# Where a state-space block's small transposes, its x activation, its input statistics and its last decay exponent stand in each slot

## The chip, the cores and the metric

The kernel runs on one core of a Trainium2 chip. The metric is the device time of one execution in microseconds. Before the change, three runs took 1,309.08, 1,309.32 and 1,306.95 us, a median of 1,309.08 us. The core's engines are TensorE (PE, its weight loads PEld), VectorE (DVE), ScalarE (ACT), GpSimd (POOL) and SyncE (SP, which issues most transfers). Each runs its own list of instructions in the order written, and they wait for one another by semaphores.

## The reference, cut to what matters

The input is 16 sequences of 256 tokens with 256 features, float32. Two blocks follow one another, each as x = x + layernorm(block(layernorm(x))).

```
proj = u @ W_in.T                          # to xBC (x, B, C), z and A_log
A    = -softplus(A_log)
xBC  = silu(conv_b + sum over 4 taps of shifted xBC * conv_w)
x, B, C = split(xBC)                       # 32 heads: x 8 wide, B and C 64 wide
per chunk of 128 tokens and head:
  L      = exp(segsum(A)), causal
  Y_diag = (C B^T * L) x
  states = B^T (exp(A_cs[last] - A_cs) * x)      # carried into the next chunk
  Y_off  = exp(A_cs) * (C states)
y = Y_diag + Y_off + D * x
out = rmsnorm(y * silu(z)) * rms_w @ W_out.T
```

The second block sends every token through two experts (gelu and relu, 256 to 512 to 256) and keeps the one that a gate chooses. The change touches the first block only.

## The kernel before, in words

The first block runs in 8 passes of two sequences each (512 tokens), the second block after it. A pass has 32 slots, n = 0 to 31, written out in the same order on every engine. In slot n:

- TensorE projects one tile of 128 channels into one of two banks (`project`, L505, six matmuls at L490 in split float32). It may write a bank once VectorE has read its last tap of the tile two back. Slots 0 and 1 project a tile of x beside one of B or C.
- ScalarE writes the newest of the four taps with its bias (`newest_tap`, L796, tile `bc`, or `xT` for x). VectorE adds the other three (`taps`, L1196), in the order: last tap of the tile before, first of this tile, product of a head, second of this tile.
- In the slots with n % 8 = 1 and 2 ScalarE applies silu to two pairs of B and C tiles in place (`silu_pairs`, L805), in slot 9 also to x (`silu_x`, L810), in slot 18 to z. Silu and exp each need a table load.
- One head is mixed: TensorE's scores of two heads in every odd slot (`scores`, L594, `p_g`), the exponents of its decay (`decay_exponents`, L580, one bank `p_d`), exp on ScalarE (`decays`, L834), the causal mask on GpSimd (L964), the product of both on VectorE (`mix`, L1202). Exponents run two to four slots ahead of the product (table `LEAD`): one each in the slots with n % 8 = 3 to 6, two in those with 7 and 0. The last of a slot is its late head, which `heads_and_octets` (L693) issues.
- Every four slots a quad of mixed heads is multiplied with x (`mix_quad`, L610, `p_y`).

Beside these stand small jobs that share two banks `p_t` in turn: a job takes the bank of the job two before it in the list `slot_jobs` (L52), and waits until that one has been read. Eight heads make an octet, whose jobs follow each other over five slots, counted by v from 0 in slots with n % 8 = 2: B transposes BT (L631, v = 0 and 1, copied out to `b_tok` by ScalarE in the slot after, L837), chunk states ST (L647, v = 2), their transposes SX (L656, v = 3, copied to `states` by VectorE, L1184) and y from the state YO (L668, v = 4). The last octet of a pass runs in slots 2 to 6 of the next one. Other jobs are x's transposes XD (L558, slot 10) and XT (L564, slots 14 and 30), the cumulative sums (L531, L537, slots 4 and 5), transposes YH, YT and the output projection OP of the pass before (YT1 in slot 18, OP1 in slot 20), and the transposes XH of the next pass's input (L502).

The statistics of the next pass's input (`norm_stats`, L1102) stand on VectorE in slots 24 and 25, their variance in slot 26; GpSimd takes the power in slot 27 and normalises in slots 28 and 29.

Of the kernel before, what the change touches and what calls it, by code (L numbers as in the profile page):

```python
# [22 lines left out]
QUADS, QH, QT = 4, 8, 8  # L23
# [28 lines left out]
def slot_jobs(n, first):  # L52
    jobs = ["XH0+", "XH1+"] if n == SLOTS - 1 else [f"ZA{c}" for c in za_blocks(n)]
    q, v, tag = octet_of(n)
    if not (tag and first):
        if v in (0, 1):
            jobs.append(f"BT{q}{v}{tag}")
        if v in (2, 3):
            jobs.append(f"{'ST' if v == 2 else 'SX'}{q}{tag}")
    if n == NEXT:  # L60
        jobs.append("XD")
    if n in X_TOKENS:
        jobs.append(f"XT{X_TOKENS.index(n)}")
    if v == 4 and not (tag and first):
        jobs.append(f"YO{q}{tag}")
    if n == 13 and not first:
        jobs.append("YH1-")
    if n == 29:
        jobs.append("YH0")
    if n in (4, 5):  # L70
        jobs.append("CST" if n == 4 else "CSK")
    if n in (7, 23):
        jobs.append(f"EC{n // HALF}")
    if not first and n in OUT_JOBS:
        jobs.append(OUT_JOBS[n])
    return jobs
# [89 lines left out]
def mamba_block(nc, w_hi, w_lo, u_in, xh_hi, xh_lo, w_up, w_down, u, w_tiles, w_za, z_bias, conv_w, conv_b, d_skip, rms_w, w_out, mats, pick, marks, cs_dram, x1_dram):  # L166


    with ExitStack() as ctx:
# [27 lines left out]
        b_tok = sb("b_tok", [P, 2, TOK])  # L197
# [136 lines left out]
        def late_heads(n, i):  # L334
            return [head for head in decay_heads(n, i)[-1:] if head[0] < PAIRS]
# [150 lines left out]
        def _(pe):  # L486
# [206 lines left out]
            def heads_and_octets(n, i):  # L693

                if n % QH:
                    for head in early_heads(n, i):
                        decay_exponents(*head)
                now = heads_at(n, i)
                if now and now[0] < PAIRS and now[1] % 2 == 0:
                    scores(*now)  # L700
                for head in late_heads(n, i):
                    decay_exponents(*head)
                if i < PAIRS:
                    for c in za_blocks(n)[1:]:
                        project_za(i, c)
                ii, q, v, tag = octet(n, i)
                if v in (0, 1):
                    b_transposes(ii, q, v, i, tag)
                if v == 2:
                    chunk_states(ii, q, i, tag)  # L710
                if v == 3:
                    state_transposes(ii, q, i, tag)
                if n == NEXT and i < PAIRS:
                    early_transposes(i)
                if n in X_TOKENS:
                    x_transposes(i, X_TOKENS.index(n))
                if v == 4:
                    y_from_state(ii, q, i, tag)

            def one_pass(i):  # L720
                first = i == 0
# [53 lines left out]
        def _(act):  # L775
# [60 lines left out]
            def copy_out(dst, t):  # L836
                nc.scalar.activation(dst, t, ACT.Copy).then_inc(s_tdone["act"], 1)  # L837

            def take(name, i):
                act.wait_ge(s_tfull, job(name, i) + 1)  # L840
                return p_t[bank(name, i)]
# [32 lines left out]
            def take_octet(n, i):  # L874

                ii, q, v, tag = octet(n - 1, i)
                if v in (0, 1):
                    copy_out(b_tok[:, v], take(f"BT{q}{v}{tag}", i)[:])
                if v == 2:
                    copy_out(st_x[:], take(f"ST{q}{tag}", i)[:, 0:2 * P])  # L880

# [7 lines left out]
            def one_pass(i):  # L889
                first = i == 0  # L890
                for n in range(SLOTS):
                    for head in last_heads(n, i) + (early_heads(n, i) if n % QH == 0 else []):
                        decays(*head)
                    if n == 3:
                        softplus(i)
                    take_octet(n, i)
                    if n == NEXT + 1:
                        take_early_x(i)
                    if n - 1 in X_TOKENS:
                        take_x(i, X_TOKENS.index(n - 1))  # L900
                    if n == 6:
                        take_cs_beyond(i)
                    if n in (8, 24):
                        take_off(i, n // HALF)
                    if n < XT:
                        newest_tap(i, 2 * n)
                    newest_tap(i, seq(n), n)
                    for head in early_heads(n, i) if n % QH else []:
                        decays(*head)
                    if n % QT in (1, 2):  # L910
                        q, h = (n // QT - 1) % QUADS, n % QT - 1
                        if n > QT or not first:
                            silu_pairs(i if n > QT else i - 1, q, h)
                        if n == QT + 1:
                            silu_x(i)
                        if n == 2 * QT + 2:
                            silu_z(i)
                    if not first and n == 2 * QT:
                        squares(i - 1)
# [143 lines left out]
        def _(dve):  # L1063
# [219 lines left out]
            def one_pass(i):  # L1283
                first = i == 0
                for n in range(SLOTS):
                    now = heads_at(n, i)
                    if n == 0 and not first:
                        taps(i - 1, TILES - 1, 0)
                    if n == 0 and now:
                        mix(*now)  # L1290
                    takes(n, i)
                    m = seq(n)
                    if n < XT:
                        if n:
                            taps(i, m - 2, 0)
                        taps(i, m - 1, 2)
                        taps(i, m - 1, 1)
                    taps(i, m - 1, 0)
                    if n == SLOTS - 1:
                        take_norm(i)  # L1300
                    taps(i, m, 2)
                    if n and now:
                        mix(*now)
                    taps(i, m, 1)
                    if n == 3:
                        softplus_sum(i)
                    if n == 12 and not first:
                        take_y_half(i - 1, 1, i)
                    if n == 28:
                        take_y_half(i, 0, i)  # L1310
                    if not first:
                        if n in (19, 22):
                            out_stats(i - 1, i, (n - 19) // 3)
                        if n == 22:
                            mean_squares(i - 1)
                            out_variance(i - 1)
                    if n in (24, 25):
                        norm_stats(i + 1, (0, 1) if n == 24 else (2, 3))
                    if n == 26:
                        norm_variance(i + 1)  # L1320

            def experts_lo(name, count):
# [486 lines left out]
```

## Time and profile before

| what | value |
|---|---|
| median of three runs | 1,309.08 us |
| profiled execution | 1,308.07 us |
| its span in the trace | 1,306.3 us |
| mean granted TensorE clock | 0.968 of full speed |
| busy TensorE, VectorE, ScalarE, GpSimd | 1,148.9, 1,036.1, 781.5, 482.6 us |

The span runs from the first to the last instruction of the trace; 1.8 us of the execution lie around it. The eight passes follow one another from 17.5 us to about 1,021 us, each some 125.4 us long; the expert block ends the program. Busy times overlap, and matmul durations include a pipeline that the next matmul fills, so TensorE's busy share is more than its share of useful time. Idle time before an instruction stands in brackets, with the engine and line whose semaphore came last.

### The profile page before, as it was taken

The page shows a single profiled execution, that of the slowest core. Times are in us where ns is not written, and L with a number is a line of the kernel's source. Part 1 is how long each engine was busy: PE and PEld are TensorE (multiplying, and loading weights), DVE is VectorE, ACT ScalarE, POOL GpSimd, SP SyncE. Part 2 cuts the span into 40 slices and gives each one's busy share as a digit, 9 for nine tenths or more (in the row PEclk, how much of TensorE's full clock was granted, in tenths as well). Part 3 has the DMA queues.
Part 4 walks back from the last instruction along what each step waited for, and adds up shares of the span by engine and source line. Part 5 has one row for each costly group of instructions (what it writes and reads, how often), then busy time and mean ns, then how long its engine had stood idle before and what let it go on. Part 6 is the DMA issues. An engine that isn't in the chain of part 4 may idle for free. (4 is left out here: it accounts for less than half of the span.)

```text
span 1306.3 us, 26508 instructions
## 1 busy us (share of the span) xinstructions
PE 1148.9 (88%) x10328; PEld 894.4 (68%) x10328; DVE 1036.1 (79%) x1927; ACT 781.5 (60%) x1158; POOL 482.6 (37%) x553
## 2 busy tenths in 40 slices
PE   2789989989998999899989998999899739999995
PEld 2566767666766676667766675767676538999995
DVE  6878889888898889888978997899798643676563
ACT  3477567666666666666667756765676604554452
POOL 2032223613261326033513431342236323567766
PEclk9899999999999999999999999999999858999998
DMA  7000000000010001000100010010000202112211
GB/s 231 8 2 3 18 9 18 20 16 9 18 34 4 6 19 34 7 3 19 34 10 1 18 35 9 1 36 17 9 19 18 98 8 67 49 49 82 65 33 49
DMA packets 33708, 38.65 MB, mean 30 GB/s; under 512 B 2709, under 2 KB 32181, under 8 KB 33073
## 3 DMA queue, kind: packets, MB, share of 16 engines
q1 hardware_dynamic: 33152, 35.92, 8.8%
q0 software_dynamic: 432, 1.05, 0.5%
q8 instruction: 82, 1.34, 0.4%
q14 instruction: 42, 0.34, 0.1%
HBM read 28.83 MB, written 9.18 MB: 29 GB/s over the span
## 5 line engine op out<-in xcount | busy, mean ns | idle before, releaser
L1196 DVE SCALAR_TENSOR_TENSOR bc<-p_proj,cw,bc 128x510 f32<-128x510 f32 (+2 forms) x768 | 560.0, 739 | 127.8 <-ACT bc L796 121.6
L964 POOL TENSOR_SCALAR_AFFINE_SELECT decay<-decay 128x512 f32<-128x512 f32 x256 | 162.3, 635 | 604.8 <-ACT decay L834 604.7
L796 ACT ACTIVATE bc<-p_proj,cb,cw 128x512 f32<-128x512 f32 x256 | 198.5, 775 | 250.9 <-PE p_proj L490 250.4
L490 PE MATMUL p_proj<-xh_hi,w_hi 128*128 128x512 f32 x544 | 243.3, 447 | 32.0 <-DVE bc L1196 21.1
L490 PE MATMUL p_proj<-xh_hi,w_lo 128*128 128x512 f32 x544 | 217.4, 400 | 0.0
L490 PE MATMUL p_proj<-xh_lo,w_hi 128*128 128x512 f32 x544 | 216.9, 399 | 0.0
L834 ACT ACTIVATE decay<-p_d 128x512 f32<-128x512 f32 x256 | 151.9, 593 | 68.8 <-PE p_d L580 68.5
L1202 DVE TENSOR_TENSOR decay<-p_g,decay 128x512 f32<-128x512 f32 x256 | 174.0, 680 | 8.5 <-PE p_g L594 8.5
L594 PE MATMUL p_g<-bc 64*128 64x128 f32 x2048 | 152.2, 286 | 16.8 <-DVE decay L1202 16.5
L594 PEld LDWEIGHTS p_g<-bc 64*128 64x128 f32 x2048 | 128.5, 189 | 52.3 <-issue 48.6
L490 PEld LDWEIGHTS p_proj<-xh_hi,w_hi 128*128 128x128 f32 x544 | 103.9, 191 | 79.6 <-DVE bc L1196 32.7
L805 ACT ACTIVATE bc<-bc 128x1024 f32<-128x1024 f32 x128 | 127.9, 1048 | 0.4
L490 PEld LDWEIGHTS p_proj<-xh_hi,w_lo 128*128 128x128 f32 x544 | 104.3, 192 | 24.5
L580 PE MATMUL p_d<-d_mov,d_stat 46*128 46x128 bf16 x1024 | 100.2, 218 | 21.6 <-ACT decay L834 21.3
L580 PEld LDWEIGHTS p_d<-d_mov,d_stat 46*128 46x128 bf16 x1024 | 62.4, 94 | 77.9 <-issue 46.5
L490 PEld LDWEIGHTS p_proj<-xh_lo,w_hi 128*128 128x128 f32 x544 | 105.0, 193 | 12.6
L1690 DVE TENSOR_TENSOR h_lo<-hid,h_hi 128x512 fp32r<-128x512 f32 x64 | 48.6, 759 | 37.9 <-ACT h_hi L1582 37.8
L1491 PE MATMUL p_dn<-w_hi,h_hi 128*128 128x256 f32 x256 | 73.2, 286 | 0.0
L1491 PE MATMUL p_dn<-w_hi,h_lo 128*128 128x256 f32 x256 | 72.6, 284 | 0.0
L610 PE MATMUL p_y<-decay,x_pad 128*32 128x128 f32 x2048 | 70.0, 278 | 2.7 <-DVE decay L1202 2.7
L1491 PE MATMUL p_dn<-w_lo,h_hi 128*128 128x256 f32 x256 | 72.4, 283 | 0.0
L1491 PE MATMUL p_up<-xh_hi,w_hi 128*128 128x512 f32 x128 | 54.0, 422 | 13.7 <-DVEq L1745 13.7
(161 smaller groups left out, 1987.5 us busy)
## 6 DMA issues: line engine op xcount, KB each, us to landing
x_in<-u SPq DMA_DIRECT2D x9, 512.0 KB, 3.9
bc<-w_tiles SPq DMA_DIRECT2D x4, 1088.0 KB, 11.4
z_raw<-u SPq DMA_DIRECT2D x8, 512.0 KB, 4.1
x_dram<-u_norm SPq DMA_DIRECT2D x8, 512.0 KB, 3.0
x_in<-x_dram SPq DMA_DIRECT2D x8, 512.0 KB, 4.0
x_res<-x_dram SPq DMA_DIRECT2D x8, 512.0 KB, 4.6
out<-y SPq DMA_DIRECT2D x8, 512.0 KB, 3.0
d_mov<-cs_dram SPq DMA_DIRECT2D x64, 12.0 KB
```

Source lines behind the costliest of these rows:

```text
L490: r = nc.tensor.matmul(out, x, y, start=(k == 0 and m == 0), stop=(last and m == 2))
L580: r = nc.tensor.matmul(p_d[:, c * P:(c + 1) * P], d_stat[rows, q, c * P:(c + 1) * P], d_mov[rows, q % 2, k // 2, c * P:(c + 1) * P], start ...
L594: r = nc.tensor.matmul(p_g[e][:, c * P:(c + 1) * P], bc[rows, tb, c * P:(c + 1) * P], bc[rows, tb + 1, c * P:(c + 1) * P], start=True, sto ...
L610: r = nc.tensor.matmul(p_y[32 * k:32 * (k + 1), c * P:(c + 1) * P], x_pad[:, at:at + 32], decay[:, (QUAD * t + k) % NL, c * P:(c + 1) * P] ...
L796: nc.scalar.activation(dst, p_proj[m % 2][:], ACT.Identity, bias=cb[:, m:m + 1], scale=cw[:, m, TAPS - 1:TAPS]).then_inc(s_tap3, 1)
L805: nc.scalar.activation(v, v, ACT.Silu).then_inc(s_silu, 1)
L834: nc.scalar.activation(decay[:, g % NL], p_d[:], ACT.Exp).then_inc(s_exp, 1)
L964: pool.affine_select(out=v, in_=v, compare_op=ALU.is_ge, fill=0.0, base=0, pattern=[[0, NBC], [1, P]], channel_multiplier=-1).then_inc(s_m ...
L1196: nc.vector.scalar_tensor_tensor(out=d3[:, :, shift:], in0=src[:, :, :SEQ - shift], scalar=cw[:, m, w:w + 1], in1=d3[:, :, shift:], op0=AL ...
L1202: nc.vector.tensor_tensor(decay[:, g % NL], p_g[g % 2][:], decay[:, g % NL], ALU.mult).then_inc(s_m, 1)
L1491: r = nc.tensor.matmul(out_, x, y, start=(first and m == 0), stop=(last and m == 2))
L1690: nc.vector.tensor_tensor(h_lo[:, m], hid[:, m % 2], h_hi[:, m].bitcast(F32), ALU.subtract).then_inc(f_hlo, 1)
```

## The change

Four things move; no instruction is added or removed. The two B transposes of an octet stand in one slot (v = 1), and so do the two copies behind them on ScalarE, one slot later. In slot 9 x is activated ahead of the pairs of B and C. The late head's exponents stand behind the slot's small jobs instead of ahead of them. The statistics of the next input move to slots 7, 11 and 23.

```diff
@@ slot_jobs
-        if v in (0, 1):
-            jobs.append(f"BT{q}{v}{tag}")
+        if v == 1:
+            jobs += [f"BT{q}0{tag}", f"BT{q}1{tag}"]
@@ heads_and_octets (TensorE)
-                for head in late_heads(n, i):
-                    decay_exponents(*head)
                 if i < PAIRS:
                     for c in za_blocks(n)[1:]:
                         project_za(i, c)
                 ii, q, v, tag = octet(n, i)
-                if v in (0, 1):
-                    b_transposes(ii, q, v, i, tag)
+                if v == 1:
+                    for h in range(2):
+                        b_transposes(ii, q, h, i, tag)
...
                 if v == 4:
                     y_from_state(ii, q, i, tag)
+                for head in late_heads(n, i):
+                    decay_exponents(*head)
@@ take_octet (ScalarE)
-                if v in (0, 1):
-                    copy_out(b_tok[:, v], take(f"BT{q}{v}{tag}", i)[:])
+                if v == 1:
+                    for h in range(2):
+                        copy_out(b_tok[:, h], take(f"BT{q}{h}{tag}", i)[:])
@@ one_pass (ScalarE)
+                        if n == QT + 1:
+                            silu_x(i)
                         if n > QT or not first:
                             silu_pairs(i if n > QT else i - 1, q, h)
-                        if n == QT + 1:
-                            silu_x(i)
@@ one_pass (VectorE)
-                    if n in (24, 25):
-                        norm_stats(i + 1, (0, 1) if n == 24 else (2, 3))
-                    if n == 26:
+                    if n in (7, 11):
+                        norm_stats(i + 1, (0, 1) if n == 7 else (2, 3))
+                    if n == 23:
                         norm_variance(i + 1)
```

TensorE at the end of slot 11 of the second pass, before: scores, exponent, the octet's second B transpose, quad (its first B transpose stands in slot 10, ahead of L558).

```order
L490 MATMUL p_proj<-xh_hi,w_lo 128x512
L594 MATMUL p_g<-bc 128x128 x8
L580 MATMUL p_d<-d_mov,d_stat 128x128 x4
L631 MATMUL p_t<-mats_sb,bc 128x128 x4
L610 MATMUL p_y<-decay,x_pad 32x128 x16
```

The same place after:

```order
L490 MATMUL p_proj<-xh_hi,w_lo 128x512
L594 MATMUL p_g<-bc 128x128 x8
L631 MATMUL p_t<-mats_sb,bc 128x128 x8
L580 MATMUL p_d<-d_mov,d_stat 128x128 x4
L610 MATMUL p_y<-decay,x_pad 32x128 x16
```

Both B transposes stand between the scores and the exponent, which has moved behind them.

TensorE at the end of slot 14, the difference: L564 is the transpose of x, L668 y from the state.

```order
 L490 MATMUL p_proj<-xh_hi,w_lo 128x512
-L580 MATMUL p_d<-d_mov,d_stat 128x128 x4
 L564 MATMUL p_t<-mats_sb,xT 128x128 x4
 L668 MATMUL p_t<-bc,states 64x128 x8
+L580 MATMUL p_d<-d_mov,d_stat 128x128 x4
 L490 MATMUL p_proj<-xh_hi,w_hi 128x512
```

The exponent goes from ahead of the two small jobs to behind them; slots 6, 22 and 30 change in the same way.

VectorE in slots 24 and 25 of the second pass, before: L1196 are the taps, L1202 the products, L1102 the statistics.

```order
L1196 SCALAR_TENSOR_TENSOR bc<-p_proj,cw,bc 128x2x254
L1102 BN_STATS stats<-x_in 128x6 x2
L1196 SCALAR_TENSOR_TENSOR bc<-p_proj,cw,bc 128x2x253
L1196 SCALAR_TENSOR_TENSOR bc<-p_proj,cw,bc 128x2x255
L1202 TENSOR_TENSOR decay<-p_g,decay 128x512
```

After, with the variance at the end of slot 23 and slot 24 behind it:

```order
L1198 SCALAR_TENSOR_TENSOR bc<-p_proj,cw,bc 128x2x254
L1110 BN_AGGR mv<-stats 128x2 x4
L1112 TENSOR_SCALAR ve<-mv 128x4
L1198 SCALAR_TENSOR_TENSOR bc<-p_proj,cw,bc 128x2x253
L1198 SCALAR_TENSOR_TENSOR bc<-p_proj,cw,bc 128x2x255
L1204 TENSOR_TENSOR decay<-p_g,decay 128x512
```

The statistics no longer stand between slot 24's second tap and its last; the variance now stands at that place in slot 23.

## Rows read from the trace of the kernel before

**Rows 1.** The page: busy us, share of the span, instructions.

```profile
PE 1148.9 (88%) x10328; PEld 894.4 (68%) x10328; DVE 1036.1 (79%) x1927; ACT 781.5 (60%) x1158; POOL 482.6 (37%) x553
```

**Rows 2.** Windows: length, busy us of PE, PEld, DVE, ACT, POOL, clock, DMA.

```profile
393.90:519.30 125.40, 114.57 (x1118) 85.57 (x1115) 108.91 (x194) 82.67 (x122) 41.64 (x54) 1.00 0.06 16
519.30:644.90 125.60, 115.83 (x1115) 86.49 (x1114) 108.95 (x194) 82.76 (x122) 41.52 (x54) 0.99 0.05 16
...
413.29:419.09 5.80, 3.46 (x39) 2.51 (x35) 3.70 (x7) 5.64 (x10) 0.88 (x2) 1.00 0.01 3
538.60:545.70 7.10, 4.76 (x40) 3.33 (x35) 4.85 (x8) 5.78 (x10) 1.29 (x2) 0.81 0.00 0
```

**Rows 3.** Waits: who waited for whom, us in total, times, longest.

```profile
ACT bc L796 <- PE p_proj L490: 250.4, 177, 3.5
...
PE p_t L631 <- ACT bc L805: 21.7, 31, 1.7
```

**Rows 4.** Timeline, fourth pass, slots 10 to 12: start, us, engine, line, idle before.

```profile
439.93 0.63 PE L631 MATMUL p_t<-mats_sb,bc 128*128 128x128 f32 x4 [0.89 <-ACT bc L805]
...
440.64 0.76 ACT L796 ACTIVATE bc<-p_proj,cb,cw 128x512 f32<-128x512 f32 x1
...
442.10 0.68 DVE L1202 TENSOR_TENSOR decay<-p_g,decay 128x512 f32<-128x512 f32 x1
...
442.93 1.16 PE L594 MATMUL p_g<-bc 64*128 64x128 f32 x16
443.89 0.39 PE L580 MATMUL p_d<-d_mov,d_stat 46*128 46x128 bf16 x4
444.21 0.66 PE L631 MATMUL p_t<-mats_sb,bc 128*128 128x128 f32 x4
444.80 1.08 PE L610 MATMUL p_y<-decay,x_pad 128*32 128x128 f32 x32
...
447.56 0.78 ACT L796 ACTIVATE bc<-p_proj,cb,cw 128x512 f32<-128x512 f32 x1 [0.23 <-PE p_proj L490]
```

**Rows 5.** Timeline, fourth pass, slot 6.

```profile
425.01 0.39 PE L580 MATMUL p_d<-d_mov,d_stat 46*128 46x128 bf16 x4
...
425.20 0.44 DVE L1184 COPY states<-p_t 64x64 f32<-64x64 f32 x2
...
425.79 1.09 PE L668 MATMUL p_t<-bc,states 128*64 128x128 f32 x16 [0.39 <-DVE states L1184]
```

**Rows 6.** Timeline, fourth pass, slots 14 and 22.

```profile
453.95 0.66 PE L564 MATMUL p_t<-mats_sb,xT 128*128 128x128 f32 x4 [0.17 <-DVE states L1184]
...
483.70 0.45 DVE L1184 COPY states<-p_t 64x64 f32<-64x64 f32 x2
...
484.29 1.09 PE L668 MATMUL p_t<-bc,states 128*64 128x128 f32 x16
```

**Rows 7.** Timeline, fourth pass, slot 19.

```profile
472.98 0.69 DVE L1128 TENSOR_TENSOR yT_lo<-p_t,yT_hi 128x512 fp32r<-128x512 f32 x1
...
474.28 1.08 PE L610 MATMUL p_y<-decay,x_pad 128*32 128x128 f32 x32
```

**Rows 8.** Timeline, fourth pass, slots 24 to 27.

```profile
494.98 0.74 DVE L1102 BATCH_NORM_STATS2 stats<-x_in 128x6 f32<-128x256 f32 x2
495.64 1.38 DVE L1196 SCALAR_TENSOR_TENSOR bc<-p_proj,cw,bc 128x506 f32<-128x506 f32 x2
...
496.42 0.50 PE L490 MATMUL p_proj<-xh_hi,w_hi 128*128 128x512 f32 x1 [0.70 <-DVE bc L1196]
...
498.19 0.76 ACT L796 ACTIVATE bc<-p_proj,cb,cw 128x512 f32<-128x512 f32 x1
...
501.24 1.16 PE L594 MATMUL p_g<-bc 64*128 64x128 f32 x16
```

**Rows 9.** Timeline, fourth pass, slot 8, and the fifth's first projections.

```profile
434.57 0.75 DVE L1196 SCALAR_TENSOR_TENSOR bc<-p_proj,cw,bc 128x510 f32<-128x510 f32 x1 [2.39 <-ACT bc L796]
...
521.89 0.50 PE L490 MATMUL p_proj<-xh_hi,w_hi 128*128 128x512 f32 x1 [0.16 <-DVE bc L1196]
```

## The prediction

> **What bounds the kernel now.** I read the page's busy line first: TensorE 88%, VectorE 79%, ScalarE 60% [rows 1]. No engine is full, so a sum of busy times decides nothing. The windows come next: a pass takes 125.40 us or, where the granted clock fell for a while, 125.60 [rows 2]. Eight passes are 1,003 us of the 1,306.3 us span; the rest is the start, the tail and the expert block, whose instructions the diff leaves alone. The list of waits shows what the change aims at: TensorE stood 21.7 us in 31 places before B transposes until ScalarE had activated B (0.70 us each), and ScalarE in turn stood 250.4 us for projections [rows 3]. So the chain changes hands. I followed it in the timeline of the fourth pass (slot 0 begins at 393.9 us): in the slots that hold the silus (n % 8 = 1, 2 and the two after) ScalarE is full, 5.64 of 5.80 us in one of them [rows 2], and everything follows it; in the others VectorE waits for ScalarE's tap, 2.39 us in slot 8 [rows 9], and ScalarE for the projection, so TensorE sets the pace. A wait is worth something only if what stands behind it is not held by the same engine.
>
> **First part: both B transposes in slot n % 8 = 3, x activated first.** Take slots 9 to 12. The first transpose waits 0.89 us at 439.93 [rows 4]. Without it the projection of slot 11 starts earlier, but the scores of slot 11 wait for the product of slot 10, which is done at 442.10 + 0.68 = 442.78. That product needs slot 10's first tap, which ScalarE starts at 440.64 behind its silus [rows 4]. Silu of x and of the first pairs only change places, so 440.64 stays, and so does 442.93 for the scores. The gain ends there. Behind the scores stood 443.89 to 444.80, a decay exponent (0.32) and one B transpose (0.59 with the start of what follows) [rows 4]. Now there are two transposes and the exponent. What one more costs is not shown back to back: more than 0.32, the exponent with its four bf16 matmuls, less than 0.59; I take 0.45, and 0.4 for the loss, as a part of the 0.59 was the start of the quad, which stays. The transpose has moved out of a stall that nothing was held up by into a stretch that TensorE sets: in slot 12 ScalarE's tap waits 0.23 us for the projection [rows 4], and with the first copy out of b_tok behind slot 11's tap instead of ahead of it, it waits longer. So slots 9 to 12 lose about 0.4 us. Could it be a gain? Only if the tap of slot 10 came earlier, and nothing ahead of it changes; bounds 0.2 to 0.6.
>
> Slots 1 to 4: ScalarE, full in slot 4 [rows 2], has the same instructions up to slot 4's tap, in another order; the chunk states wait for its second copy at the same moment. I count 0.
>
> Slots 17 to 20: the second transpose now takes its bank from job YT1, two jobs back, instead of from the first. VectorE frees YT1 with yT_lo at 472.98 + 0.69 = 473.67 [rows 7], as before, since its order here is tied to ScalarE's tap. So the second transpose cannot start before 473.7. It takes 0.45, then the moved exponent 0.32: the quad that started at 474.28 starts at about 474.53 [rows 7]. Loss 0.25, bounds 0 to 0.35.
>
> **Second part: the slot's last exponent behind the small jobs.** Its work is the same, 0.32 us. But in slots 6, 14, 22 and 30 it covered a wait. In slot 6 it ran at 425.01; VectorE's copies of the states end at 425.20 + 0.44 = 425.64, and the job y_from_state behind it still waited 0.39 us, to 425.79 [rows 5]. Moved behind that job, it leaves TensorE idle until the same 425.79 and is then paid in full: next projection 0.32 later. VectorE does not come sooner; it reaches these copies without waiting. Slots 14 (0.17 us of wait already, for the same copies) and 22 (copies end 484.15, job at 484.29) are alike [rows 6]. Slot 30 has slot 14's pattern, but there the next pass's second projection waits 0.16 us for VectorE [rows 9], so half is hidden: 0.15. Bounds for each: 0 (TensorE arrives after the copies anyway, which I assume for slot 6 in passes in which the clock has fallen) and 0.32. The other slots of the exponent wait for nothing that it covered. That its decay comes a microsecond later on ScalarE costs nothing: it is needed two slots on, some 8 us.
>
> **Third part: the statistics.** Two bn_stats cost 0.66 us (494.98 to the next start at 495.64) ahead of slot 24's last tap, and the projection of slot 26 then waits 0.70 us for that tap [rows 8]. Gone, slot 26's and slot 27's projections start earlier. The scores of slot 27 are then held by slot 26's product, again behind a ScalarE tap fixed by silus, at 498.19: 0.8 to its end and VectorE's start, 0.66 for VectorE's tap, 0.68 for the product, 0.15 to the scores, 500.48 instead of 501.24 [rows 8]. From these 0.76 goes what slot 11 lost too, 0.4 for the transpose that now stands behind the scores: gain 0.35, bounds 0 and 0.76. Where the statistics go, in slots 7, 11 and 23, VectorE's next first tap waits for ScalarE in any case, 2.39 us in slot 8 [rows 9]; if that cover were gone, 0.66 per pass and slot.
>
> **The sum**, in us over the program: slots 9 to 12, 8 × 0.4 = 3.2; slot 6, 4 × 0.32 = 1.3; slot 14, 7 × 0.32 = 2.2; slot 22, 8 × 0.32 = 2.6; slots 17 to 20, 8 × 0.25 = 2.0; slot 30, 8 × 0.15 = 1.2; statistics, 8 × −0.35 = −2.8; in the tail a transpose and an exponent on an otherwise idle TensorE, estimated at one of each, 0.8. Together +10.5 on the profiled execution's 1,308.07 us: 1,318.6. That execution lies within the runs shown (1,306.95 to 1,309.32, median 1,309.08), so I forecast 1,318.5 us, 0.7% slower. With each term at its bounds the sum goes from about −4 to +19.
>
> **Rivals.**
> 1. *The exponents cost nothing.* If TensorE reaches slots 6, 14, 22 and 30 after the copies, since its stalls upstream now lie elsewhere, 7.3 us of the sum go, and with the statistics worth their full 0.76 another 8 × 0.41 = 3.3: 1,308. For it: the wait in slot 22 is short. Against it: in slots 6 and 14 there is still a wait behind the exponent. This is no change; 15%.
> 2. *The stalls before the transposes are on the path after all.* The 21.7 us [rows 3] go, and the statistics give 8 × 0.76 = 6: 1,308 − 28 = 1,280 at the most; with a fifth of that, 1,302. Against it: ScalarE's fixed taps at 440.64 and 498.19. 20%, nearly all of it at the small end.
> 3. *The clock falls more often.* In slot 4 TensorE idles over 2 us for ScalarE; the granted clock over that slot was 1.00 in one pass and 0.81 in another, that is, part of it ran at 1.2 GHz, and the slot took 7.10 us instead of 5.80 [rows 2]. The change leaves TensorE idle earlier in slot 3 and longer in slot 4. Most was regained (the pass took only 0.20 more); if it fell in all passes and nothing was regained, 8 × 1.3 = 10 on top: 1,329. It decides from the point at which the fall reaches the cumsums' copies on VectorE. 10%.
> The Trainium skill has a rule for this rival (TensorE: Matmul & The Clock Gate, "A second HAM failure mode: psum-queue depth-cycling"): short idles between groups of matmuls that cycle through PSUM banks make the clock swing back and forth. By that rule the fifth pass, with its 0.81, would be the normal case; the trace agrees for some passes only, as the fourth kept 1.00 through the same idle [rows 2].
>
> **How the numbers follow.** Forecast 55%, rival 1 15%, rival 2 20%, rival 3 10%. A difference under 0.2% (2.6 us) can't be told from none here: below 1,306.5 is faster, above 1,311.7 slower. Faster is rival 2, 0.20; same is rival 1, 0.15; slower is the forecast and rival 3, 0.65. The forecast's own range is 1,312 to 1,324. The whole range goes down into rival 2's small end and up to rival 3: 1,301 to 1,327.
>
> **What would show it.** Right: the waits of B transposes on silus are gone from the list, and projections that wait for VectorE's taps and scores that wait for its products have grown by about as much; y_from_state and the x transposes wait some 0.3 us more for the copies of the states; the second transpose of slot 19 waits for yT_lo; a pass takes 126.4 to 127 us. Wrong: a pass of 125.4 us or less; the tap of slot 10 or 26 coming earlier in its pass; no longer wait in slots 6, 14 and 22; a VectorE that waits less in slots 8 and 24 and so holds up projections with its statistics.

## The result, and the profile after

The changed kernel takes 1,324.82 us (median of four runs, 1,324.42 to 1,327.13) against 1,308.31 us for four of before: a ratio of 1.0132, 95% interval 1.0119 to 1.0145. It is 1.3% slower. The profiled execution took 1,324.42 us (before 1,308.07), its span is 1,322.7 us, its mean granted clock 0.971.

The page's busy line of the kernel after, in the columns of [rows 1]:

```profile
PE 1160.4 (88%) x10328; PEld 896.2 (68%) x10328; DVE 1038.6 (79%) x1927; ACT 788.6 (60%) x1158; POOL 483.8 (37%) x553
```

The shares are the same, and TensorE is 11.5 us busier with the same 10,328 instructions. So the 16 us are a matter of order: waits, overlaps and the clock. Two passes of after by windows, in the columns of [rows 2] (the third pass, in which the clock fell, and the fourth, in which it did not):

```profile
271.92:399.83 127.91, 117.54 (x1116) 86.77 (x1114) 109.36 (x194) 83.58 (x122) 41.65 (x54) 0.99 0.06 16
399.83:526.98 127.15, 116.03 (x1117) 85.81 (x1115) 109.13 (x194) 83.57 (x122) 41.69 (x54) 1.00 0.06 16
```

An undisturbed pass went from 125.34 us (from projection to projection) to 127.15, that is 1.81 more, and this eight times is 14.5 of the 16.4 us.

The list of waits of after (who waited for whom, us in total, times, longest), beside [rows 3]:

```profile
PE p_proj L490 <- DVE bc L1198: 30.4, 43, 2.1
...
PE p_g L594 <- DVE decay L1204: 29.2, 49, 2.0
...
PEld p_t L564 <- DVE states L1186: 10.0, 15, 0.7
PEld p_t L668 <- DVE states L1186: 8.9, 12, 1.1
```

The row of B transposes that wait for ScalarE's silu (21.7 us before) is gone. Before, projections waited 21.1 us for VectorE's taps and scores 16.5 us for its products. Now they wait 30.4 and 29.2: 22.0 us more, about as much as the stall was. That the sizes meet is in part chance, since the statistics and the exponents act on these rows too. In the kernel with the transposes alone (below) the stall is gone as well, and the two rows stand at 43.1 and 27.8, 33.3 us more. The stall has changed its name and saved nothing. The weight loads of the x transposes and of y_from_state wait 10.0 and 8.9 us for the copies of the states, where they waited 5.1 and 3.6.

The chain itself, in the fourth pass, slots 11 and 12 of after (timeline: start, us, engine, line, idle before), which answers to [rows 4]:

```profile
446.12 0.51 PE L490 MATMUL p_proj<-xh_hi,w_hi 128*128 128x512 f32 x1 [0.48 <-DVE bc L1198]
446.67 0.76 ACT L797 ACTIVATE bc<-p_proj,cb,cw 128x512 f32<-128x512 f32 x1
...
448.13 0.68 DVE L1204 TENSOR_TENSOR decay<-p_g,decay 128x512 f32<-128x512 f32 x1
448.96 1.16 PE L594 MATMUL p_g<-bc 64*128 64x128 f32 x16 [1.18 <-DVE decay L1204]
450.05 1.09 PE L631 MATMUL p_t<-mats_sb,bc 128*128 128x128 f32 x8
451.07 0.39 PE L580 MATMUL p_d<-d_mov,d_stat 46*128 46x128 bf16 x4
451.40 1.08 PE L610 MATMUL p_y<-decay,x_pad 128*32 128x128 f32 x32
...
454.16 0.78 ACT L797 ACTIVATE bc<-p_proj,cb,cw 128x512 f32<-128x512 f32 x1 [0.79 <-PE p_proj L490]
```

Slot 10 has become 1.18 us shorter, so the projection of slot 11 starts 1.04 us earlier in its pass than before; and the scores behind it wait 1.18 us for the product at 448.13, which hangs on ScalarE's tap at 446.67. The pass begins 5.89 us later than before, and 446.67 is 6.03 after 440.64: that tap did not come sooner, but 0.14 later in its pass. Behind the scores stand both transposes (1.02 from start to start) and the exponent (0.33), and slot 12's tap now waits 0.79 us for its projection (before 0.23).

### The profile page after: what moved, and what is told of

Its sections match the earlier page's. It is cut to its first block and busy times, and to the rows that moved or that the text cites. A ratio compares the mean times of both kernels' runs of the same rounds, so it can differ in the third digit from the quotient of the medians.

```text
span 1322.7 us, 26508 instructions
## 1 busy us (share of the span) xinstructions
PE 1160.4 (88%) x10328; PEld 896.2 (68%) x10328; DVE 1038.6 (79%) x1927; ACT 788.6 (60%) x1158; POOL 483.8 (37%) x553
## 5 line engine op out<-in xcount | busy, mean ns | idle before, releaser
L490 PE MATMUL p_proj<-xh_hi,w_hi 128*128 128x512 f32 x544 | 243.5, 448 | 41.5 <-DVE bc L1198 30.4
L594 PE MATMUL p_g<-bc 64*128 64x128 f32 x2048 | 153.4, 287 | 29.2 <-DVE decay L1204 29.2
L580 PEld LDWEIGHTS p_d<-d_mov,d_stat 46*128 46x128 bf16 x1024 | 57.6, 94 | 59.3 <-issue 48.3
## 6 DMA issues: line engine op xcount, KB each, us to landing
bc<-w_tiles SPq DMA_DIRECT2D x4, 1088.0 KB, 11.5
```

What stands on the lines that cost most here:

```text
L490: r = nc.tensor.matmul(out, x, y, start=(k == 0 and m == 0), stop=(last and m == 2))
L580: r = nc.tensor.matmul(p_d[:, c * P:(c + 1) * P], d_stat[rows, q, c * P:(c + 1) * P], d_mov[rows, q % 2, k // 2, c * P:(c + 1) * P], start ...
L594: r = nc.tensor.matmul(p_g[e][:, c * P:(c + 1) * P], bc[rows, tb, c * P:(c + 1) * P], bc[rows, tb + 1, c * P:(c + 1) * P], start=True, sto ...
```

## The experiments

Slot differences below are those of the starts of each slot's first projection, of two profiled executions, in the same pass. The kernel before was run again beside each group.

**The statistics alone.**

```diff
-                    if n in (24, 25):
-                        norm_stats(i + 1, (0, 1) if n == 24 else (2, 3))
-                    if n == 26:
+                    if n in (7, 11):
+                        norm_stats(i + 1, (0, 1) if n == 7 else (2, 3))
+                    if n == 23:
```

> The kernel before with only the statistics moved to slots 7, 11 and 23. Theory (each stretch as in the prediction): the scores of slot 27 come 0.7 to 0.8 us earlier in every pass and nothing is paid elsewhere, 8 x 0.75 = 6 us faster, about 1,302 us. Rival (the gain is given back where the statistics now stand, or was hidden anyway): within 2 us of before.

Measured 1,301.91 us against 1,307.78, ratio 0.9956 [0.9941, 0.9971]: 5.9 us faster, as expected. Slot 25 is 0.52 shorter, slot 26 0.30, and slot 27 0.03 to 0.07 longer, together 0.77 per pass. The wait of slot 26's projection, 0.70 us in [rows 8], is 0.18 here:

```profile
494.46 0.51 PE L490 MATMUL p_proj<-xh_hi,w_hi 128*128 128x512 f32 x1 [0.18 <-DVE bc L1196]
```

**The late exponents alone.**

```diff
@@ heads_and_octets
-                for head in late_heads(n, i):
-                    decay_exponents(*head)
...
+                for head in late_heads(n, i):
+                    decay_exponents(*head)
```

> The kernel before with only the late exponents moved behind the small jobs. Theory: slots 5-6, 13-14 and 21-22 each 0.3 us longer, 29 to the next slot 1 by 0.15, and 0.15 more in each of slots 11, 19 and 27, where scores, transposes and exponent are now in another order: 1.3 to 1.5 us a pass, 10 to 12 us slower, about 1,319 us. Rival (the doubled transposes carry the loss, the exponents cost nothing): within 2 us of before.

Measured 1,324.28 us, ratio 1.0142 [1.011, 1.0175]: 16.5 us slower, as much as the whole change, and half as much again as I had expected. Two of its six runs lie near 1,333 us; the other four have a median of 1,323.25, 15.5 us above before. The slots that lost are more than the four I had costed: 3 (0.10), 11 (0.14), 13 and 14 (0.32 together), 19 (0.32), 21 and 22 (0.34), 27 (0.12), 29 and 30 (0.33), with 0.16 regained in slot 0. Slots 4 to 6 lose between nothing and 2.2 us from pass to pass: in the profiled run the granted clock fell there in six of the eight passes, in before in three and in after in two. So a part of what this kernel loses is the clock, which the changed kernel pays less of.

**The transposes together and x first, alone.**

```diff
-                if v in (0, 1):
-                    b_transposes(ii, q, v, i, tag)
+                if v == 1:
+                    for h in range(2):
+                        b_transposes(ii, q, h, i, tag)
...
+                        if n == QT + 1:
+                            silu_x(i)
                         if n > QT or not first:
                             silu_pairs(i if n > QT else i - 1, q, h)
-                        if n == QT + 1:
-                            silu_x(i)
...
```

> The kernel before with only the two B transposes in one slot and x activated first. Theory: slots 9 to 12 and 25 to 28 each 0.45 us longer, slots 1 to 4 and 17 to 20 unchanged, 8 x 0.9 = 7 us slower, about 1,315 us. Rival (the stalls ahead of the transposes were on the path): 5 to 20 us faster than before.

Measured 1,314.51 us, ratio 1.0044 [1.0022, 1.0065]: 6.7 us slower. Slots 10 and 11 change by −1.18 and +1.62, slots 18 and 19 by −0.93 and +0.98, slot 27 by +0.43. So pulling the stall out of slot 10 gains nothing, and one more transpose behind the scores costs 0.43.

**All but the late exponents** (the changed kernel, with one edit undone).

```diff
+                for head in late_heads(n, i):
+                    decay_exponents(*head)
                 if i < PAIRS:
...
-                for head in late_heads(n, i):
-                    decay_exponents(*head)
```

> The changed kernel with the late exponents back ahead of the small jobs. Theory: what the exponents cost is gone, 11 to 13 us, and the gain of the statistics stands nearly for the loss of the transposes: 1,309 to 1,313 us. Rival (the transposes carry the loss): 1,320 us or more.

Measured 1,308.73 us, ratio 1.0006 [0.9992, 1.002]: no difference from before. The first and third part cancel (6.7 − 5.9 = 0.8; measured 0.95), and the 16 us are the second part's. In a pass in which the clock did not fall the second part costs 1.65 us: 127.15 in after against 125.50 here.

**Late exponents only in the slots of the state transposes** (5, 13, 21, 29). In this and the next three kernels the late head stands behind the small jobs in one kind of slot only.

```diff
-                for head in late_heads(n, i):
+                behind = n % QH == 5
+                for head in [] if behind else late_heads(n, i):
                     decay_exponents(*head)
...
+                for head in late_heads(n, i) if behind else []:
+                    decay_exponents(*head)
```

> The kernel before with the late exponent behind the small jobs only in slots 5, 13, 21 and 29, where the job is the transpose of the chunk states and nothing that the exponent covered waits. Theory of the prediction (the loss is a lost cover): slot 13 as long as before, total within 1 us of before. Theory from the changed kernel's trace (an exponent behind transposes costs 0.26 us more than behind the scores, whatever waits): slots 13, 21 and 29 each 0.26 to 0.3 us longer; slots 14, 22 and 30 get a little of it back, since TensorE comes later to their waits; 0.2 to 0.5 us a pass net, 2 to 4 us slower, about 1,311 us.

Measured 1,311.64 us, ratio 1.0029 [1.0017, 1.0041]: 3.0 us slower. Slots 13, 21 and 29 each lose 0.26 to 0.28, though nothing waits there. But slots 14 and 30 give 0.26 back, and slot 22 0.09: what is late ahead of the copies of the states is absorbed by the wait for them. What lasts comes from slot 21 (0.19 with slot 22) and from slots 4 to 6. These take 13.53 us in the one later pass without a fall of the clock, as in before, and 13.9 to 14.2 in the six in which it fell.

**Late exponents only in the slots of y_from_state** (6, 14, 22, 30).

```diff
+                behind = n % QH == 6
```

> The kernel before with the late exponent behind the small jobs only in slots 6, 14, 22 and 30, where it covered the wait for VectorE's copies of the states. Theory of the prediction (lost cover): slot 6 by 0.3 in passes whose clock did not fall, slots 14, 22 and 30 each by 0.25 to 0.32 us, the last half regained: 7 us slower, about 1,315 us. Rival (the order alone costs): these slots change by less than 0.1 us, total within 2 us of before.

Measured 1,321.93 us, ratio 1.0083 [1.0059, 1.0108]: 13.3 us slower, where I had expected about 1,315. Slot by slot the expectation held: 14, 22 and 30 lose 0.31 to 0.34 each, slot 6 0.33 in passes without a fall of the clock, slot 0 regains 0.17. The timeline of slot 6, beside [rows 5]: the wait has gone from 0.39 to 0.71, and the exponent is paid behind it.

```profile
428.90 1.09 PE L668 MATMUL p_t<-bc,states 128*64 128x128 f32 x16 [0.71 <-DVE states L1187]
429.93 0.39 PE L580 MATMUL p_d<-d_mov,d_stat 46*128 46x128 bf16 x4
430.26 0.50 PE L490 MATMUL p_proj<-xh_hi,w_hi 128*128 128x512 f32 x1
```

Its six runs fall into two at 1,314 us and four at 1,322, and the profiled one is of the four. By the last slot of the last pass it is 8.2 us behind, and 2.2 come back between that slot and the experts. Another 7.7 us lie in the expert block, which no edit touches (218.6 us from the first up-projection to the start of the last matmul, 210.9 in before). Windows of its start in this kernel (columns as in [rows 2]):

```profile
1086.00:1091.00 5.00, 4.33 (x12) 3.17 (x12) 0.00 (x0) 1.97 (x2) 0.00 (x0) 0.71 0.52 118
1091.00:1108.00 17.00, 16.04 (x50) 13.57 (x51) 5.02 (x11) 6.40 (x11) 0.00 (x0) 0.54 0.14 48
```

The same two stretches of before:

```profile
1080.00:1085.00 5.00, 5.00 (x12) 3.80 (x12) 0.00 (x0) 1.97 (x2) 0.00 (x0) 0.50 0.44 115
1085.00:1102.00 17.00, 16.25 (x102) 14.25 (x101) 9.85 (x26) 9.76 (x16) 4.14 (x4) 0.98 0.14 49
```

In before the granted clock is 0.50 for the first 5 us and then full; TensorE does 102 matmuls in the next 17 us. Here the clock rose early, within the first 5 us, TensorE ran dry (1.62 us of waiting for the gate's operand, 0.75 in before), and the clock was back at half for most of the 17 us, in which it did 50. The rows of that wait in this kernel:

```profile
1089.95 0.39 PE L1494 MATMUL p_up<-xh_hi,w_lo 128*128 128x512 f32 x1
1091.96 0.24 PE L1494 MATMUL p_gt<-gt_hi,xh_hi 128*128 128x2 f32 x1 [1.62 <-DVE gt_lo L1655]
...
1093.50 0.63 PE L1494 MATMUL p_up<-xh_lo,w_hi 128*128 128x512 f32 x1
```

The same kind of matmul takes 0.39 us ahead of the wait and 0.63 behind it. So 7.7 us of the profiled run's difference are the clock at the start of the experts. For the other three upper runs this is not shown, but their mean granted clock (0.964 to 0.967, against 0.976 and 0.977 of the two lower ones) fits. I take the 5.5 us of the two lower runs (1,314.14 against 1,308.65) as the edit's. The profiled run of the second experiment, one of its two near 1,333, loses the same in its experts (218.0 us). There the clock rose 5.2 us after the first up-projection, hardly earlier than in before (5.7), but TensorE waited 1.51 us for the gate's operand and the clock fell again. Common to both is the longer wait, not the early rise. What sends a run into the one or the other is open.

**Late exponents only in the slots of the B transposes** (3, 11, 19, 27; one transpose per slot, as before).

```diff
+                behind = n % QH == 3
```

> The kernel before with only one thing changed: in slots 3, 11, 19 and 27 the last decay exponent stands behind the B transpose (one transpose per slot, as before) and not ahead of it. Lost cover alone: only in slot 19 did the exponent run while TensorE was waiting for a bank, so +0.32 us per pass there and nothing in slots 3, 11 and 27: +2.6 us, about 1311. Cost of the order as well: an exponent behind scores has its weight load hidden, one behind a transpose has not, which costs 0.12 us in each of slots 3, 11 and 27 too: 0.68 us per pass, +5.5 us, about 1314. No cost: 1308.

Measured 1,311.91 us against 1,308.43, ratio 1.003 [1.0019, 1.0042]: 3.5 us slower. The slots are those of the second theory: 3 +0.10, 11 +0.15, 19 +0.32, 27 +0.10, that is 0.67 per pass, and the profiled run is 5.3 us behind at the last slot of the last pass. From there to the experts it takes 61.4 us where before takes 64.1, so 2.7 come back; the last 59 us of it ran at a granted clock of 0.73, in before at 0.67. That stretch varies without an edit to it: it takes 62.1 us in the kernel with the statistics alone. The timeline of slot 11 in this kernel, with the weight loads (PEld) of the transposes and the exponent:

```profile
444.73 1.16 PE L594 MATMUL p_g<-bc 64*128 64x128 f32 x16
445.82 0.66 PE L631 MATMUL p_t<-mats_sb,bc 128*128 128x128 f32 x4
445.82 0.42 PEld L631 LDWEIGHTS p_t<-mats_sb,bc 128*128 128x128 f32 x4
446.41 0.39 PE L580 MATMUL p_d<-d_mov,d_stat 46*128 46x128 bf16 x4
446.41 0.22 PEld L580 LDWEIGHTS p_d<-d_mov,d_stat 46*128 46x128 bf16 x4 [0.17 <-issue]
446.73 1.08 PE L610 MATMUL p_y<-decay,x_pad 128*32 128x128 f32 x32
```

In before the exponent's weight load in this place (the matmuls are in [rows 4]) reads:

```profile
443.78 0.32 PEld L580 LDWEIGHTS p_d<-d_mov,d_stat 46*128 46x128 bf16 x4
```

Nothing waits for another engine in either. From the scores' start to the quad's, before takes 1.87 us (0.96, 0.32 and 0.59) and this kernel 2.00 (1.09, 0.59, 0.32). The exponent takes 0.32 and the transposes 0.59 in either place; the 0.13 lies between the scores and what stands behind them. In before that is the exponent, whose load begins at 443.78, while the scores still run. Here it is the transposes, whose load begins at 445.82, with their own matmul. (The exponent's load, behind a transpose, now also begins only with its own matmul, after 0.17 us in which it waited for nothing that the profile shows.) In the fourth pass of before an exponent starts 0.96 to 0.99 us behind the start of the scores wherever it waits for nothing; in after the transposes in its place start 1.09 behind it, in all eight slots. That the load makes the difference is argued from these starts; no run changes the load alone.

**Late exponents only in the slots of the chunk states** (4, 12, 20, 28).

```diff
+                behind = n % QH == 4
```

> The kernel before with only one thing changed: in slots 4, 12, 20 and 28 the last decay exponent stands behind the chunk states and not ahead of them. If the parts of the second edit simply add up, what is left for these slots is small: the whole edit alone cost about 15 us, of which the slots of the x transposes took 3, those of y_from_state 5.5 and those of the B transposes about 5.5, so 0 to 2 us slower, 1308 to 1310.5. The rival is the clock: in slot 4 TensorE then has nothing to run between its projections and the chunk states, the granted clock falls in more passes, and at the 0.5 to 1.2 us that a fall cost per pass it is 4 to 10 us slower, 1312 to 1318, with the drift in slots 4 to 6 and none elsewhere.

Measured 1,312.07 us, ratio 1.003 [1.002, 1.004]: 3.6 us slower, between the two. The drift is where the rival has it: slots 12, 20 and 28, which hold no scores, are unchanged within 0.04, while slot 4 loses 1.9 us in four of the passes, and slots 5 and 6 give back half of it. Slots 4 to 6 take 14.5 us in six of the eight passes, 13.52 in the fourth of before. Windows of these slots in the second and fourth pass, and rows of slot 4 in the fourth, in this kernel:

```profile
162.53:176.04 13.51, 10.26 (x96) 7.55 (x92) 11.27 (x20) 8.61 (x15) 2.13 (x4) 1.00 0.04 10
414.10:428.56 14.46, 11.48 (x97) 8.31 (x93) 11.36 (x20) 8.61 (x15) 1.99 (x4) 0.88 0.04 11
```

```profile
418.50 1.08 PE L647 MATMUL p_t<-b_tok,x_dec 128*32 128x128 f32 x16 [2.73 <-ACT b_tok L840]
419.51 0.60 PE L580 MATMUL p_d<-d_mov,d_stat 46*128 46x128 bf16 x4
```

And in before:

```profile
162.35:176.15 13.80, 11.46 (x96) 8.47 (x92) 11.25 (x20) 8.42 (x15) 1.93 (x3) 0.88 0.05 11
413.29:426.81 13.52, 10.17 (x96) 7.59 (x92) 11.27 (x20) 8.50 (x15) 2.13 (x4) 1.00 0.05 13
```

```profile
417.11 0.39 PE L580 MATMUL p_d<-d_mov,d_stat 46*128 46x128 bf16 x4 [2.15 <-ACT decay L834]
417.69 0.64 PE L647 MATMUL p_t<-b_tok,x_dec 128*32 128x128 f32 x16 [0.18 <-ACT b_tok L837]
```

Before, an exponent split TensorE's idle in slot 4 into 2.15 and 0.18 us. Without it the idle was 2.73 in one piece, the granted clock over the three slots was 0.88, and the same chunk states took 1.08 us, not 0.64. But the idle alone does not decide: in the second pass of this kernel TensorE idles 2.73 us too, the clock stays at 1.00 and the three slots take 13.51 us, while in the second pass of before it falls after 2.16 and 0.18 us of idle. In the two kernels that move the exponents of slots 5 (and 13, 21, 29) or 3 (and 11, 19, 27), and so keep the one in slot 4 in its place, it fell in six and in seven passes. So the number of falls is not shown to be the edit's. What one costs is: 0.3 us in before (13.80 against 13.52), 1.0 us here (14.5 against 13.51).

The four kernels that move the exponents in one kind of slot add up: 3.0 + 5.5 + 3.5 + 3.6 = 15.6 us, against 15.5 for the second part alone (for the second part and for y_from_state by the lower group of runs). With the two other parts, 15.5 + 6.7 − 5.9 = 16.3, and the change measured 16.5. That the totals meet so closely is in part luck, since the clock fell in slot 4 in two to seven passes, depending on the kernel, and in after in two only; the account by slots below does without it.

**The copies of the states one tap earlier on VectorE**, on the kernel before: if y_from_state waits for them, they should gain.

```diff
-                if v == 3:
+                if v == 3 and i == PAIRS:
                     take_states(ii, q, i, tag)
...
+            def early_states(n, i):
+                ii, q, v, tag = octet(n, i)
+                if v == 3:
+                    take_states(ii, q, i, tag)
...
+                    early_states(n, i)
```

> The kernel before with VectorE's two copies of the states one tap earlier (ahead of the second tap of slots 5, 13, 21 and 29 instead of ahead of the last tap in the next slot), so that the wait that the exponent half covers gets shorter from the other side. If these copies hold TensorE up in slots 6, 14, 22 and 30, as the prediction says: 0.45, 0.24, 0.13 and 0.1 us less, 0.6 to 0.9 us a pass, 5 to 7 us faster, about 1,302 us. If TensorE has slack there: within 1 us of before.

Measured 1,304.66 us against 1,308.65, ratio 0.9972 [0.9962, 0.9982]: 4.0 us faster, a little under the expectation. Slot 6 gains 0.21 in passes without a fall of the clock and slot 22 0.13, some 2.7 us together; where the rest comes from was not traced. Slots 14 and 30 gain nothing. In slot 14 the x transposes do start 0.21 earlier, but y_from_state behind them then waits for VectorE's `y_sum` and starts at 454.70, in before at 454.68:

```profile
454.70 1.09 PE L668 MATMUL p_t<-bc,states 128*64 128x128 f32 x16 [0.30 <-DVE y_sum L1229]
```

**Both gains together**, the statistics moved and the copies earlier (the two diffs above).

> The statistics of the change and the earlier copies of the states together, nothing else: the gains stand in different slots and add, 1,301.9 less 5 to 7, about 1,296 us, faster than both kernels. If they share a cover: 1,300 us or more.

Measured 1,302.77 us, ratio 0.9959 [0.9944, 0.9974]: 5.9 us faster, as with the statistics alone, where 11 to 13 were expected. Slots 6 and 22 gain as before, but slots 24 to 26 together gain 0.49 where the statistics alone gained 0.82 (slot 24 loses 0.35, slot 25 regains it, and slot 26 gains nothing), and an undisturbed pass takes 124.5 us in both kernels. Why was not followed further. No kernel measured is faster than the one with the statistics alone, 0.4% below the one before.

## Why the prediction was right or wrong

The direction came out. The time, 1,324.8 us, lies in the whole range (1,301 to 1,327) but just outside the forecast's own (1,312 to 1,324); it is covered because the range went up to rival 3, the clock, which did not come. That is luck. The sum was 10.5 us on the profiled execution where 16.35 were measured. Step by step, per pass, in the undisturbed fourth:

| slots | predicted | measured |
|---|---|---|
| 1 to 5 | 0 | 0.00 |
| 6 | +0.32 in 4 passes | +0.32 |
| 9 to 12 | +0.40 | +0.57 |
| 13, 14 | +0.32 | +0.32 |
| 17 to 20 | +0.25 | +0.36 |
| 21, 22 | +0.32 | +0.33 |
| 25 to 28 | −0.35 | −0.22 |
| 29, 30 and the next 0 | +0.15 | +0.16 |

**First part: right, and for the reason given.** The taps of slots 10 and 26 did not come sooner, the stalls before the transposes became stalls of scores and projections, and the transpose behind the scores cost 0.43 in the experiment without late exponents, 0.40 in the sum. Over slots 9 to 12 and 25 to 28 that was 6.4 us in the sum; alone it measured 6.7.

**Third part: right.** 0.76 per pass before the transpose's 0.40 is taken off, 6.1 us; alone it measured 0.77 and 5.9.

**Second part: the term that was mis-sized.** The sum held 7.3 us for slots 6, 14, 22 and 30 and 2.0 for slot 19; alone it measured 15.5, a part of it the clock. Between after and the kernel without late exponents it is 1.65 per pass without a fall, 13.2 in eight. The cover that I saw is there when it is moved by itself, with the price I gave: 0.31 to 0.34 us in each of the four slots. The step that failed is the sentence "The other slots of the exponent wait for nothing that it covered." For slot 4 it is wrong: there the exponent ran inside TensorE's wait for ScalarE, though slots 5 and 6 give that back in a pass without a fall of the clock. In the others nothing waits; that the exponent therefore costs the same in either place does not follow. Rows of after for slots 13 and 14:

```profile
456.48 1.16 PE L594 MATMUL p_g<-bc 64*128 64x128 f32 x16
457.57 0.44 PE L656 MATMUL p_t<-mats_sb,st_x 128*128 128x128 f32 x2
457.94 0.39 PE L580 MATMUL p_d<-d_mov,d_stat 46*128 46x128 bf16 x4
458.27 0.66 PE L621 MATMUL p_t<-mats_sb,y_half 128*128 128x128 f32 x4
458.68 0.48 PE L490 MATMUL p_proj<-xh_hi,w_hi 128*128 128x512 f32 x1
...
460.55 0.66 PE L564 MATMUL p_t<-mats_sb,xT 128*128 128x128 f32 x4 [0.23 <-DVE states L1186]
461.27 1.09 PE L668 MATMUL p_t<-bc,states 128*64 128x128 f32 x16
462.29 0.39 PE L580 MATMUL p_d<-d_mov,d_stat 46*128 46x128 bf16 x4
```

The same slot 13 of before, with the exponent ahead of the state transposes:

```profile
449.88 1.16 PE L594 MATMUL p_g<-bc 64*128 64x128 f32 x16
450.88 0.39 PE L580 MATMUL p_d<-d_mov,d_stat 46*128 46x128 bf16 x4
451.19 0.44 PE L656 MATMUL p_t<-mats_sb,st_x 128*128 128x128 f32 x2
451.46 0.60 PE L621 MATMUL p_t<-mats_sb,y_half 128*128 128x128 f32 x4
451.82 0.48 PE L490 MATMUL p_proj<-xh_hi,w_hi 128*128 128x512 f32 x1
```

From the scores to the projection it is 1.94 us before and 2.20 after, the same sixteen, four, two and four matmuls in another order: 1.00, 0.31, 0.27 and 0.36 against 1.09, 0.37, 0.33 and 0.41. So slots 13 and 14 cost what I had said, but not where: 0.27 of it is order, in slot 13, and only 0.06 stands in slot 14, where the two losses overlap. Slots 21 and 22 (0.29 and 0.04) and 29 and 30 (0.27 and 0.06) are alike. So in three of the four slots the forecast met the measurement by luck: the order cost ahead of the wait is nearly as large as the cover, and only one of them is paid. In slots 11 and 27 the same order cost, 0.13 each, came on top; in slot 3, 0.11, it was absorbed in the idle of slot 4. In slot 19 the late head adds the whole of its 0.33, since it had run beside the wait for a bank. After, the second transpose is held by yT_lo as predicted:

```profile
479.84 1.45 PE L631 MATMUL p_t<-mats_sb,bc 128*128 128x128 f32 x8
479.89 0.69 DVE L1130 TENSOR_TENSOR yT_lo<-p_t,yT_hi 128x512 fp32r<-128x512 f32 x1
481.22 0.39 PE L580 MATMUL p_d<-d_mov,d_stat 46*128 46x128 bf16 x4
481.55 1.08 PE L610 MATMUL p_y<-decay,x_pad 128*32 128x128 f32 x32
```

The eight transposes take 1.38 us there, 1.02 in slot 11. The Trainium skill (TensorE: Matmul & The Clock Gate, "The mechanism") has a rule that bears on the order cost: a weight load that goes to row groups which the running matmuls do not use, or to the background buffer, is pulled ahead of them. The trace of slot 11 agrees with the part on row groups: the exponent takes rows 0 to 45 there, the last of the scores rows 64 to 127, and its load starts inside the scores; the loads of 128 rows behind the scores, and the exponent's behind 128 rows, do not start early. Other places do not agree: in slot 31 of before the exponent takes rows 64 to 109, and its load starts at 517.58, 0.04 us ahead of its own matmul and while the scores still run. The projections' loads of 128 rows run behind matmuls of 128 rows at a pace of 0.23 us, hardly more than the load's own 0.19. There the measurement decides. So which property of the two kinds of matmul makes the difference, rows or type, stays open.

**What else the 6 us between sum and measurement are.** The three groups of slots above that came out 0.11 to 0.17 higher are 8 × 0.41 = 3.3 us. Slot 6 was counted in four passes, as I took the clock to fall in the others; in after it fell in two, so 0.6 more belongs there. The two falls cost 0.7 to 0.8 us each (127.91 and 127.95 against 127.15 to 127.2), where the three of before cost 0.2 to 0.3: some 0.8 more. The tail, from the last slot to the experts, came out 0.9 longer (0.8 predicted); as it varies by 2 us between kernels that do not touch it, this agreement shows little. About 1 us is left that I cannot assign.

**The rivals.** Rival 1, exponents that cost nothing, is out: they cost the most. Rival 2, stalls that are on the path, is out by the kernel with the transposes alone, which lost the stall and is 6.7 us slower. Rival 3, the clock, did not come in after: it fell in two passes of eight, in before in three. In the kernel with late exponents in slots 4, 12, 20 and 28 alone it fell in six and cost 1.0 us each time, near the 1.3 that I gave. But it fell as often in kernels that leave slot 4 alone; that the move makes it fall is not shown. By the rule of the Trainium skill that the prediction weighed (TensorE: Matmul & The Clock Gate, "A second HAM failure mode: psum-queue depth-cycling") a pass with a fall would be the normal case; the trace of after agrees for two passes of eight.

**The signs I named.** Seen: the waits of B transposes gone, 22.0 us more for projections and scores, the longer waits for the states, yT_lo in slot 19. Missed: a pass of 126.4 to 127 us (127.15), and the longer wait of slot 14 itself, which is 0.23 us where 0.17 + 0.32 was the forecast.

## What to carry to other kernels

Before a stall is removed, follow the engine that ends it: if the next consumer hangs on the same engine's fixed work, the stall moves one instruction down and whatever took its place is paid. Small work that "waits for nothing" can still be cheap only where it stands; price a move by the start-to-start times of the whole group in both orders, not by the piece's own time. And take a mixed change apart before it is judged: here one third of it, alone, makes the kernel 0.4% faster.

## What the runs showed of the hardware

- Order alone costs: with the bf16 matmuls of 46 rows between two groups of transposes the same 26 matmuls take 0.26 us more than with them between scores and transposes (2.20 against 1.94 us), with no wait on any other engine.
- The same idle did and did not bring the granted clock down. After 2.73 to 2.76 us in one piece, slots 4 to 6 ran at 0.88 in six passes and at 1.00 in one; after 2.14 to 2.18 and 0.18 us, at 0.88 in three and at 1.00 in four. With the two orders of work behind the idle a fall cost 1.0 and 0.3 us.
- A risen clock can be lost again: in one start of the experts it rose in the first 5 us, TensorE then waited 1.62 us, and 17 us ran at a granted clock of 0.54 instead of 0.98, some 7.7 us in all. A wait of 0.75 us at the same place in before did not lose it.
